# First feed-forward to linear attention: another order of the first group's work in five engine queues

**Profile.** The page is one execution under the profiler, slowest core; times in us unless marked ns, Lnnn a source line. Parts: engine busy times, 40 slices in busy tenths (PEclk is TensorE's granted clock), DMA queues, the critical chain, the costliest instruction groups (busy, mean ns, idle before and its releaser), DMA issues.

```text
span 653.7 us, 14023 instructions
## 1 busy us (share of the span) xinstructions
PE 583.4 (89%) x5407; PEld 429.3 (66%) x5407; DVE 488.2 (75%) x1009; ACT 351.8 (54%) x658; POOL 306.8 (47%) x353
## 2 busy tenths in 40 slices
PE   4889999799999987978999978999999987799996
PEld 3778887466666677956776764655665554477775
DVE  6969887466666643889998857877877775799872
ACT  5632322344444442258998654544554435799973
POOL 7432111122323222547788666445454335377763
PEclk9979999799999999999999979999999998799999
DMA  9400000000000000000000000000000000001011
GB/s 255 118 2 1 3 1 3 1 1 1 2 1 2 2 24 12 2 0 1 2 1 2 1 1 1 3 1 2 2 3 1 2 2 2 1 17 34 17 33 32
DMA packets 15909, 9.56 MB, mean 15 GB/s; under 512 B 1447, under 2 KB 15719, under 8 KB 15845
## 3 DMA queue, kind: packets, MB, share of 16 engines
q1 hardware_dynamic: 15844, 8.68, 5.0%
HBM read 6.59 MB, written 2.10 MB: 13 GB/s over the span
## 4 chain that ended last, share of the span: by engine, by line
PE 43%; DVE 22%; POOL 13%; issue 11%; ACT 10%; DMA 1%; POOLq 0%; SPq 0%; DVEq 0%; ACTq 0%
PE ps L1247 6%; PE ps L1387 4%; PE ps L1428 4%; PE ps L1263 4%; PE ps L1404 3%; PE ps L1409 3%; PE ps L1498 3%; DVE r L873 3%; DVE m L913 3%; PE ps L1254 3%; POOL G L317 3%; POOL arena L410 3%; ACT S L531 2%; ACT qbd L557 2%; PE ps L1420 2%
## 5 line engine op out<-in xcount | busy, mean ns | idle before, releaser
L375 POOL TENSOR_TENSOR A<-S,r 126x512 f32<-126x512 f32 x36 | 37.8, 1049 | 145.0 <-DVE r L876 132.8
L410 POOL TENSOR_SCALAR_AFFINE_SELECT arena<-arena 128x1024 f32<-128x1024 f32 x32 | 35.9, 1123 | 70.2 <-ACT arena L706 70.2
L317 POOL TENSOR_TENSOR G<-S,hoff 128x704 f32<-128x704 f32 x32 | 48.7, 1521 | 31.1 <-DVE S L1009 29.0
L1404 PE MATMUL ps<-wguT,xnt 128*128 128x352 f32 x128 | 52.6, 493 | 10.5 <-ACT xnt L615 9.2
L706 ACT ACTIVATE arena<-ps 128x1024 f32<-128x1024 f32 x32 | 32.7, 1023 | 48.3 <-PE ps L1498 48.3
L1428 PEld LDWEIGHTS ps<-wdT,xnt 128*128 128x128 f32 (+1 forms) x384 | 51.3, 196 | 8.6 <-ACT xnt L622 2.6
L1428 PE MATMUL ps<-wdT,xnt 128*128 128x128 f32 (+1 forms) x384 | 55.0, 280 | 1.9 <-ACT xnt L622 1.9
L1094 DVE TENSOR_TENSOR arena<-ps,XN 128x1024 f32<-128x1024 f32 x32 | 39.2, 1224 | 16.8 <-PE ps L1498 16.8
L873 DVE TENSOR_REDUCE r<-S 126x16 f32<-126x512 f32 x36 | 24.7, 685 | 32.7 <-ACT S L531 32.7
L1409 PE MATMUL ps<-wguT,xnt 128*128 128x352 f32 x128 | 45.0, 475 | 0.0
L535 ACT ACTIVATE arena<-ps 128x456 f32<-128x456 f32 x36 | 19.9, 552 | 42.5 <-PE ps L1263 42.5
(11 more groups left out here) (201 smaller groups left out, 1509.3 us busy)
## 6 DMA issues: line engine op xcount, KB each, us to landing
X<-in_x SPq DMA_DIRECT2D x8, 256.0 KB, 5.4
out<-X SPq DMA_DIRECT2D x8, 256.0 KB, 2.3
arena<-in_wqkvT SPq DMA_DIRECT2D x4, 256.0 KB, 5.2
band<-in_band SPq DMA_DIRECT2D x1, 897.8 KB
arena<-in_wqkvT SPq DMA_DIRECT2D x1, 512.0 KB, 7.9
early<-in_wfc SPq DMA_DIRECT2D x1, 512.0 KB, 9.1
kI<-in_scaled_eye SPq DMA_DIRECT2D x1, 192.0 KB
XN<-in_wattn SPq DMA_DIRECT2D x1, 192.0 KB, 2.4
```

What stands on the lines that cost most here:

```text
L317: tt(out=hgrid, in0=hmoved[k], in1=hoff[k][:, :], op=ALU.subtract).then_inc(s["fh_grid"], 1)
L375: tt(out=A1v[:, w % NW, :].rearrange("p (h m) -> p h m", m=M), in0=S1v[:, w % NW, :].rearrange("p (h m) -> p h m", m=M), in1=r1[:, 3, w % ...
L410: nc.gpsimd.affine_select(out=masked[n % 2][:, 8:16, :], in_=raw.rearrange("p (h t) -> p h t", t=P), pattern=[[0, 8], [1, P]], compare_op= ...
L1404: mm(ps[:, GATE_BANK, 0:F], xT[t // QD % 2][:, t % QD, :], wguT[:, 0:F], start=True, stop=True).then_inc(s["f_gate"], 1)
```

**Timings so far.**

| | before |
|---|---|
| time, median of 3 runs | 652.81 us (652.07 to 653.67) |
| the profiled execution's own time | 655.61 us |
| its span in the profile | 653.7 us |
| PE busy | 583.4 us (89%) |
| DVE busy | 488.2 us (75%) |
| ACT busy | 351.8 us (54%) |
| POOL busy | 306.8 us (47%) |
| chain that ended last | PE 43%, DVE 22%, POOL 13%, issue 11%, ACT 10%, DMA 1% |

**Computes.**

```python
def ffn(x, w_gate, w_up, w_down):            # fp4_linear: operands rounded in blocks of 16
    h = silu(fp4_linear(x, w_gate)) * fp4_linear(x, w_up)
    return fp4_linear(h, w_down)

def linear_attention(x):                      # 16 heads of 8
    q, k, v = split(x @ W_attn + b_attn)
    q, k = elu(q) + 1, elu(k) + 1
    kv_t   = kv_(t-1) + k_t v_t^T             # causal state of each head
    ksum_t = ksum_(t-1) + k_t
    y_t = (q_t kv_t) / (q_t . ksum_t + 1e-6)
    return y @ W_proj + b_proj

x = x + attention_a(layernorm(x))
x = x + ffn(layernorm(x))
x = x + linear_attention(layernorm(x))
x = x + ffn(layernorm(x))
```

**Patch.** In the first feed-forward's last steps, group 0's work stands ahead of the last pair's in each queue: on GpSimd the product of q with the running sum (`lin_qk(0)`) ahead of step 16; on ScalarE the exponentials inside step 15, group 1's normalisation and group 0's `lin_pk` inside step 16, group 1's q exponential and the first raw copy inside step 17; on VectorE the scan directly behind the feature map, the denominator ahead of step 17 and the first mask ahead of step 18; on TensorE denominators, group 1's transposes and the transposed reciprocals inside step 16 ahead of the last pair's transposes, and group 1's q projection and the first scores between steps 16 and 17. Apart from that, in every iteration of phase 3 of the loop over tiles, VectorE's statistics of tile n-1 stand behind `qbd` and no longer ahead of it. No instruction is added or removed.

```diff
@@ -419,9 +419,9 @@
             layernorm_moments(1, QN - 1)
             g.wait_ge(s["b_loaded"], 16 * 8)
             for r in range(PN + 3):
-                step0(r)
                 if r == 16:
                     lin_qk(0)
+                step0(r)
                 finish0(r)
                 if r == 15:
                     lin_cap(0, eq, "lin_eq_done", "lin_eq_capped")
@@ -647,8 +647,14 @@
                     q = (r + FILL) // 2
                     if 0 <= r + 1 < PN:
                         silu(2 * r + 2)
+                    if p == 0 and r == PN + 1:
+                        lin_spread(0)
+                        lin_xbT(1)
                     if 0 <= r - 2 < PN:
                         hT_copy(r - 2)
+                    if p == 0 and r == PN - 1:
+                        lin_exp_q(0)
+                        lin_exp_k(0)
                     if 0 <= r + 1 < PN:
                         silu(2 * r + 3)
                     if r % 2 == 0 and 0 < q <= QN:
@@ -659,8 +665,12 @@
                         normalise(q + 1)
                     if 0 <= r < PN:
                         offset_h(r)
+                    if p == 0 and r == PN:
+                        lin_norm(1)
+                        lin_pk(0)
                     if p == 0 and r == PN + 1:
-                        lin_spread(0)
+                        lin_exp_q(1)
+                        lin_raw(0)
                     if 0 <= r - 2 < PN:
                         down_copy(r - 2)
                 return step, normalise
@@ -720,15 +730,6 @@
                     lin_norm(0)
                 if r == 14:
                     lin_xbT(0)
-                if r == 15:
-                    lin_exp_q(0)
-                    lin_exp_k(0)
-                    lin_norm(1)
-                if r == 16:
-                    lin_pk(0)
-            lin_xbT(1)
-            lin_exp_q(1)
-            lin_raw(0)
             lin_exp_k(1)
             for n in range(TILES):
                 q, phase = (n + 1) // QD + 1, (n + 1) % QD
@@ -1119,9 +1120,12 @@
             v.wait_ge(s["att_x_done"], TILES)
             tile_stats(1, TILES - 1)
             for r in range(PN + 3):
+                if r == PN + 1:
+                    lin_den(0)
                 if r == PN + 2:
                     lin_qn(0)
                     lin_qbd(0)
+                    lin_mask(0)
                 step0(r)
                 if r == 14:
                     v.wait_ge(s["b_loaded"], 16 * 8)
@@ -1130,12 +1134,9 @@
                 if r == 15:
                     v.wait_ge(s["lin_bias_qk"], 1)
                     lin_phi(0)
+                    lin_scan(0)
                 if r == 16:
-                    lin_scan(0)
                     lin_v(0)
-                if r == 17:
-                    lin_den(0)
-            lin_mask(0)
             for n in range(TILES):
                 q, phase = (n + 1) // QD + 1, (n + 1) % QD
                 if n > 0:
@@ -1144,10 +1145,10 @@
                     lin_qn(q)
                 if n + 1 < TILES:
                     lin_mask(n + 1)
+                if q < TILES // QD and phase == 3:
+                    lin_qbd(q)
                 if n > 0:
                     lin_stats(n - 1)
-                if q < TILES // QD and phase == 3:
-                    lin_qbd(q)
                 if q < TILES // QD and (phase == 0 or n == 0):
                     lin_phi(q)
                 if q < TILES // QD and phase == 1:
@@ -1443,6 +1444,10 @@
                         down_mms(r - 2)
                     if 0 <= r + 2 < PN:
                         gate(2 * r + 4)
+                    if p == 0 and r == PN:
+                        lin_den_mms(0)
+                        lin_transposes(1)
+                        lin_rdenT(0)
                     if 0 <= r - 1 < PN:
                         h_transposes(r - 1)
                 return step
@@ -1537,8 +1542,6 @@
             for r in range(PN + 3):
                 if r < 2:
                     pe.wait_ge(s["att_x_done"], TILES - 1 + r)
-                if r == 17:
-                    lin_den_mms(0)
                 step0(r)
                 if r == 13:
                     pe.wait_ge(s["fx_moved"], ffn_quads(0, QN))
@@ -1549,11 +1552,10 @@
                     lin_k_mm(0)
                 if r == 15:
                     lin_v_mms(0)
-            lin_rdenT(0)
-            lin_transposes(1)
-            lin_q_mm(1)
-            pe.wait_ge(s["fh_moved"], ffn_pairs(0, PN))
-            lin_scores(0)
+                if r == 16:
+                    lin_q_mm(1)
+                    pe.wait_ge(s["fh_moved"], ffn_pairs(0, PN))
+                    lin_scores(0)
             lin_k_mm(1)
             pe.wait_ge(s["f_x_done"], PN)
             for n in range(TILES):
```

**Effect.** Run time stayed within half a per cent, down by 0.48%.

The kernel after takes 650.7 us (median of 17 runs, 646.42 to 653.55) against 654.11 us before (median of 17 runs, 651.51 to 657.41). The ratio is 0.9952, 95% interval 0.9935 to 0.9969: faster by 0.48%, some 3.1 us (the two medians lie 3.4 us apart). The profiled execution's span fell from 653.7 to 649.3 us, but 1.3 us of that lie ahead of the changed stretch: VectorE's small bias instruction, the last one ahead of it, starts at 368.27 us before and at 366.93 after. From that instruction to the end it is 285.4 us before and 282.4 us after, 3.1 us less. The two traces are one execution each, and both spent more time at half clock than most: the mean granted clock was 0.974 in the profiled one before and 0.976 in the one after.

What follows compares the result with a forecast made beforehand. No engine is full; each queue waits at the seam for a chain over the other engines, so order decides. 652.8 - 2.7 (seam) - 2.3 (loop) = 647.8 us, range 645.3 to 650.6.

Steps and rivals of the forecast that it cites:

- The table load would begin some 3.8 us: At the seam, ScalarE's table load for group 0's exponentials, at 375.97 us before, would begin near 372.2 us.
- 2.1 us would be given back: At the seam, the last pair's down products and group 1's k projection would stand behind the first scores, costing about 2.1 us.
- Moving the statistics behind the block diagonals: In seven phase-3 loop iterations with a group to prepare, statistics would fall into idle time, saving 7 x 0.33 = 2.3 us.
- the chain of waits: In the loop: VectorE's mask, statistics and aggregate, then block diagonals, whose end releases scores; 0.33 us of it would go.
- TensorE's slower work at the seam: At the seam, slower work on TensorE could take one or two us of the gain at the loop's start.
- The strongest way to the other side: The last pair's late output statistics hold GpSimd's moments, cap and tile 1 selection: about 655 us; slower by over 0.3%: 0.03.

Runs made afterwards that it cites:

- the seam alone: The whole change with the loop's statistics back ahead of the block diagonals, against the kernel before: ratio 0.9953 (0.9927 to 0.9979).

**Why the prediction was half right.**

The kernel became 0.48% faster (654.1 to 650.7 us, ratio 0.9952, interval 0.9935 to 0.9969). The main cause is one step of the new order: ScalarE's two exponentials of the linear attention's first group, with the table load ahead of them, now stand ahead of the last feed-forward pair's offsets. GpSimd had idled 3.13 us for them. With that step alone the kernel took 0.9966 of the time before (0.9950 to 0.9983), and the third tile of the loop over tiles came 3.6 us earlier; with everything of the change but that step, it took 1.0014 (0.9992 to 1.0035), and the third tile came no earlier. Whether the rest adds to the gain the times don't tell (the intervals of 0.9966 and 0.9952 overlap); in the traces it adds 0.4 us at the third tile. Positions below are told by ScalarE's raw copy of the scores, one for each tile, counted from VectorE's small bias instruction ahead of the seam.

The prediction said 647.8 us, a gain of 5.0, from two terms.

- *The table load would begin some 3.8 us and GpSimd's caps some 3.1 us earlier, and the first scores 4.9 us earlier, of which 2.1 us would be given back, so that the loop begins 2.7 us earlier.* The mechanism was right: the load began 3.7 us earlier, the caps 3.2, the first scores 5.4. That the next cap then came 2.4 us earlier, close to the 2.7, is partly luck. With the full clock the new seam is worth 4.0 us at the loop's start (second and third raw copy with the seam alone), and in the trace of the whole change a half-clock stretch behind the first scores took 1.7 of it. The prediction also took more of the change for this than it needed: with the exponentials left where they were, the product in front of the last pair's quantisation and the other moves bring 3.3 us at the product and nothing at the third tile.
- *Moving the statistics behind the block diagonals would take 0.33 us off each of seven iterations, 2.3 us in all.* This step failed: it brought nothing, and its 2.3 us are more than the 1.9 by which the gain fell short (3.1 instead of 5.0). With that part alone the kernel took 1.0019 (1.0001 to 1.0038) of the time before, and every interval between two raw copies stayed the same to 0.02 us, with 285.4 us from the bias instruction to the end both times. The prediction read the chain of waits as if the block diagonals had to start when VectorE was free. They could not run then: GpSimd's selection of masked scores, 1.09 us long, starts as soon as the raw copy is there, and VectorE's first block diagonal did not get through beside it. Before it took 0.97 us and after it 1.39 us, against 0.47 us for the same instruction elsewhere, and ended 0.28 and 0.29 us behind the selection's end. The statistics had filled time in which VectorE was shut out, so taking them away opened a wait of the same length. With the selection cut from 1.09 to 0.3 us (one head of eight selected, the other seven left stale), the same reordering took the interval behind each such iteration from 4.43 to 4.15 us in the traces; the times of those two kernels, 0.9908 and 0.9915, are too uncertain to show it.
  The Trainium skill, page "SBUF — State Buffer", section "Who interferes with whom", says that VectorE's tensor_scalar in a two-port mode and GpSimd share a pair of ports, and that whoever comes first holds it for the whole instruction. On the exclusion the trace agrees: the first block diagonal ended 0.28 and 0.29 us behind the selection in both orders. On who comes first it decides nothing: in the new order VectorE's record starts at 406.37 us and the selection's at 406.38, yet VectorE was the one that ended late. The same section of the Trainium skill's page also says that an operation with a single input outside those modes doesn't contend. The trace agrees here too: the statistics kept their 0.28 us under the selection.
- *TensorE's slower work at the seam could take a microsecond or two.* This came, and was larger: 2.7 to 2.8 us. The old seam had TensorE at 1.2 GHz for 6.8 us; in the new one that is gone, and 6.8 us at half clock in all stand behind the first scores. In the trace of the whole change they are two stretches, and the first interval between raw copies is 5.57 us instead of 3.92, the third 7.14 instead of 6.02. With the seam alone they are one stretch, and the third interval is 8.75. There the third raw copy came 4.0 us earlier than before, the fifth 1.3.
- *The sum had no term for what stands behind the loop.* It changed: the last feed-forward's start had 13.6 us at half clock before and 6.8 us after, and from the last raw copy to the end it took 1.8 us less. In the traces 1.3 us of the gain were there at the fifth raw copy and 1.8 us were added here, which makes the 3.1 us that the times show. So the total is near the forecast partly by luck: 4.0 us from the seam instead of 2.7, nothing from the loop instead of 2.3, 2.8 taken by the clock at the loop's start and 1.8 given in an untouched stage.

So the measured 650.7 us lies 0.1 us above the range's upper end, with the kernel before itself at 654.1 us in these runs, 1.3 us slower than the time that the sum started from. In relation to before, the forecast was 0.9923 and the measurement 0.9952. The strongest way to the other side, the last pair's statistics holding GpSimd, did not come about: in the new kernel GpSimd's moments started at 392.8 us, right behind the cap at 392.2, and did not hold it.

Why the half-clock stretches stand where they do in the last stage is not settled. They stood elsewhere in kernels whose loop began at another time. Three extra matmuls in TensorE's wait at the seam took those at the loop's start away (fifth raw copy 41.3 us behind the bias instruction instead of 43.3). In that trace others appeared between 525 and 563 us and took it all back, and the ratio was 0.9952 again. Each kernel has one trace here, so how constant they are from execution to execution is only seen where kernels share a stretch: of the four kernels with the new seam, the two with the statistics behind the block diagonals had 7.14 and 7.21 us in the third interval between raw copies, the two with the statistics ahead 8.75 and 8.75. The executions without a trace show how much hangs on it: those of the whole change spread from 646.42 us at a mean granted clock of 0.986 to 653.55 us at 0.974.

**What to carry to other kernels.**

An instruction taken off a chain pays only if what stands behind it can run at once: before counting its length, look at what GpSimd does in that time, and compare the duration of the next VectorE instruction there with its duration elsewhere. When a seam between two stages is reordered in every queue, find the longest idle time that one engine spends there for the new stage's first result, and move that result's producer alone first; here moving two instructions brought 3.6 of the 4.0 us that the whole list of moves brought at the third tile. A gain in front of a stage with a full TensorE is to be followed to the end of the program, since the granted clock can take it back or add to it later, here some 150 us behind the seam.

**What the runs showed of the hardware.**

- VectorE's 128x512 f32 tensor_scalar with both operands in SBUF takes 0.47 us, and did not get through beside a GpSimd affine_select: it took 0.97 or 1.39 us, according to where in the 1.09 us selection it began, and ended 0.28 to 0.29 us behind it. Beside a GpSimd addition of 128x512 it took 1.18 us and ended 0.28 us behind it. The wait stands inside VectorE's instruction, so the profile shows it as busy time. Statistics of 128x128 under the same selection took 0.28 us as elsewhere. It goes the other way too: in the kernel before, a selection that began at 399.46 us, inside VectorE's scan (398.84 to 400.58), took 2.01 us instead of 1.09.
- The granted clock fell to 1.2 GHz after some waits of TensorE and not after others of the same length. In the kernel with the seam alone it fell at 397.5 us, behind some 1.7 us of waiting for GpSimd's product, and stayed down for 6.8 us though TensorE was busy; the same wait at 401.1 to 402.8 us in the kernel before was followed by no fall, nor was one of 1.76 us before 385.55 us in the kernel with the seam alone. A stretch of 6.8 us at half clock cost the chain 2.7 us (interval 8.75 instead of 6.02 us), two of 3.4 us cost 1.7 and 1.1 us.
- In kernels whose loop ran 1 to 4 us earlier, or 1.4 us later at its end, than before, the time at half clock in the untouched start of the last feed-forward lay between 6.8 and 13.7 us, and the time from the last raw copy to the end between 107.6 and 110.8 us. The two don't go together strictly: 13.6 us at half clock went with 109.6 us in the kernel before and 13.7 with 110.8 in the one with only the exponentials moved.
